# The remaining first-layer units on four 64x64 array tiles, casts moved between steps, four banks in the downsampling

## The edit

The remaining 64 units of a step are no longer one 128x128 matmul over 448 columns into bank 2, but four matmuls over 224 columns on 64x64 tiles of the array: partition half s of `us`, column half x, into the partitions of x of bank 3 + s. Units 0 to 127 go to banks 1 and 2. The four come first in `step_b`, and ScalarE squares them first. Bank 4 is now shared with the output of `step_c`, so `step_b` waits for the copy of bank 4 to `gs`, and `step_c` for the two squares that read it. `he` is laid out by column half, its copies and the matmuls of `step_c` that read it are cut in two.

VectorE's casts (`job_hq`) are called in two parts, of which the first is put a step (SA) or half a step (SB) earlier; one eviction of SA goes behind ScalarE's squares. The downsampling uses banks 4 to 7 in turn, not 4 and 5, and the last job of SA comes two groups earlier in it.

```diff
         def squares(n, par):
-                for k in (0, 2):
-                    a.wait_ge(ma["b"], 3 * n + k // 2 + 2)
-                    nc.scalar.activation(hs[:, par, k // 2, :], ps[:, 1 + k, 0:PW], ACT.Square)\
-                        .then_inc(ma["hs"], 1)
-                a.wait_ge(ma["b"], 3 * n + 4)
-                nc.scalar.activation(he[PAD:128, par, 0, :], ps[PAD:128, 2, 0:PW], ACT.Square)\
-                    .then_inc(ma["hs"], 1)
-                nc.scalar.activation(he[0:PAD, par, 1, :], ps[0:PAD, 2, 0:PW], ACT.Square)\
-                    .then_inc(ma["hs"], 1)
+                a.wait_ge(ma["b"], 3 * n + 2)
+                for x in range(2):
+                    r = slice(PAD * x, PAD * x + PAD)
+                    nc.scalar.activation(he[r, par, x, :, :], ps[r, 3:5, 0:W2], ACT.Square).then_inc(ma["hs"], 1)
+                for k in range(2):
+                    a.wait_ge(ma["b"], 3 * n + k + 3)
+                    nc.scalar.activation(hs[:, par, k, :], ps[:, 1 + k, 0:PW], ACT.Square).then_inc(ma["hs"], 1)
...
             def linear(n, par, first=False):
-                copy(he[PAD:PAD + C1, par, 1, :], us[PAD:PAD + C1, :]).then_inc(ma["ul"], 1)
+                for s in range(2):
+                    i = copy(he[PAD:PAD + C1, par, 0, s, :], us[PAD * s:PAD * s + C1, 0:W2])
+                i.then_inc(ma["ul"], 1)
...
-            def step_b(n):
+            def step_b(n, early=False):
                 p.wait_ge(ma["us"], n + 2)
                 p.wait_ge(ma["hs"], 4 * n + 1)
+                if not early:
+                    p.wait_ge(ma["gs"], n)
+                p.sem_inc(s_apart, 1)
+                for s, x in ((0, 0), (1, 1), (0, 1), (1, 0)):
+                    rows, to = slice(PAD * s, PAD * s + C1), slice(PAD * x, PAD * x + PAD)
+                    i = mm(ps[to, 3 + s, 0:W2], c_w1[rows, 1, to], us[rows, x * W2:(x + 1) * W2], start=True, stop=True)
+                i.then_inc(ma["b"], 1)
                 for s in range(2):
                     rows = slice(PAD * s, PAD * s + C1)
-                    mm(ps[:, 1 + 2 * s, 0:PW], c_w1[rows, 2 * s, :], us[rows, :], start=True, stop=True)\
+                    mm(ps[:, 1 + s, 0:PW], c_w1[rows, 2 * s, :], us[rows, :], start=True, stop=True)\
                         .then_inc(ma["b"], 1)
-                mm(ps[:, 2, 0:PW], c_w1[:, 1, :], us[:, :], start=True, stop=True).then_inc(ma["b"], 1)
...
-            def step_c(n, par):
+            def step_c(n, par, after=True):
                 p.wait_ge(ma["gs"], n + 1)
+                if after:
+                    p.wait_ge(ma["hs"], 4 * n + 7)
                 p.wait_ge(ma["uc"], n + 2)
                 p.wait_ge(ma["ul"], n + 2)
-                p.wait_ge(ma["hs"], 4 * n + 3)
+                p.wait_ge(ma["hs"], 4 * n + 5)
                 for s in range(2):
                     mm(ps[PAD * s:PAD * s + PAD, 4, 0:PW], c_w2q[:, 0, :], hs[:, par, s, :], start=True, stop=False)
-                p.wait_ge(ma["hs"], 4 * n + 5)
-                for s in range(2):
-                    i = mm(ps[PAD * s:PAD * s + PAD, 4, 0:PW], c_w2q[:, 1 + s, :], he[:, par, s, :], start=False, stop=True)
+                for x in range(2):
+                    for s in range(2):
+                        i = mm(ps[PAD * s:PAD * s + PAD, 4, x * W2:(x + 1) * W2], c_w2q[:, 2 - x, :], he[:, par, x, s, :],
+                               start=False, stop=(x == 1))
                 i.then_inc(ma["c"], 1)
...
             def down_f(i, k):
-                if k > 1:
-                    p.wait_ge(ta["x"], i * NG + k)
-                mm(ps[0:H, 4 + k % 2, 0:CG * W], dnT[:, :], zT[:, k % 2, :], start=True, stop=True).then_inc(ta["f"], 1)
+                if k > 3:
+                    p.wait_ge(ta["x"], i * NG + k - 2)
+                mm(ps[0:H, 4 + k % 4, 0:CG * W], dnT[:, :], zT[:, k % 2, :], start=True, stop=True).then_inc(ta["f"], 1)
```

More of the change, by code:

```diff
@@ L182, in build @@
         hs = sb("hs", [128, 2, 2, PW])
-        he = sb("he", [128, 2, 2, PW])
+        he = sb("he", [128, 2, 2, 2, W2])
         gs = sb("gs", [128, PW])
@@ L593, in job_relu, with job_hq @@
             nc.vector.tensor_scalar(h, h, f_b1[:, S["l"], hh:hh + 1], 0.0, ALU.add, ALU.max).then_inc(L["hr"], 1)
-        def job_hq(v, S, n):
+        def job_hq(v, S, n, parts=(0, 1)):
             L = S["L"]
-            for hh in range(2):
+            for hh in parts:
                 v.wait_ge(L["hr"], 2 * n + hh + 2)
@@ L705, in _ @@
         def _(g):
-            for buf in (posb[:, :], pr[:, :, :], xT[:, :, :], qs[:, :, :], ysl[:, :, :], he[:, :, :, :]):
+            for buf in (posb[:, :], pr[:, :, :], xT[:, :, :], qs[:, :, :], ysl[:, :, :], he[:, :, :, :, :]):
                 nc.gpsimd.memset(buf, 0.0).then_inc(s_cm, 1)
@@ L947, in step_uc @@
                 v.wait_ge(ma["us"], n + 2)
-                nc.vector.tensor_copy(he[0:C1, par, 0, :], us[0:C1, :]).then_inc(ma["uc"], 1)
+                for s in range(2):
+                    i = nc.vector.tensor_copy(he[0:C1, par, 1, s, :], us[PAD * s:PAD * s + C1, W2:2 * W2])
+                i.then_inc(ma["uc"], 1)
             def step_gt(n):
@@ L1058, in body @@
                         centers(ks, rn, j, t)
-                    if s == 2 and ks:
-                        job_var(v, rn, ks)
+                    if s == 2:
+                        if ks:
+                            job_var(v, rn, ks)
+                        if j is not None:
+                            job_hq(v, SA, na, (0,))
                     if s == 3:
                         if j is not None:
-                            job_hq(v, SA, na)
+                            job_hq(v, SA, na, (1,))
                         if ks:
@@ L1068, in body @@
                                   nb + 1 if b is not None else None)
+                    if s == 3 and b is not None:
+                        job_hq(v, SB, nb, (0,))
                     if i is not None:
@@ L1080, in body @@
                     if s == 2:
+                        if b is not None:
+                            job_relu(v, SB, nb, 0)
                         if j is not None:
                             job_relu(v, SA, na, 1)
+                    if s == 3:
                         if b is not None:
-                            job_relu(v, SB, nb, 0)
-                    if s == 3:
+                            job_relu(v, SB, nb, 1)
+                            job_hq(v, SB, nb, (1,))
                         if j is not None:
                             job_y(v, SA, na)
-                        if b is not None:
-                            job_relu(v, SB, nb, 1)
-                            job_hq(v, SB, nb)
                     if i is not None:
@@ L1152, in down @@
                                             xr[:, :, k * CG:(k + 1) * CG].rearrange("p a b -> p b a"),
-                                            ps[0:H, 4 + k % 2, 0:CG * W].rearrange("p (b a) -> p b a", b=CG), ALU.add)\
+                                            ps[0:H, 4 + k % 4, 0:CG * W].rearrange("p (b a) -> p b a", b=CG), ALU.add)\
                         .then_inc(ta["x"], 1)
-                    if k == 3:
+                    if k == 1:
                         tail_2(j)
-                    if k == 6:
+                    if k == 4:
                         tail_3(j)
@@ L1355, in body @@
                     if s == 2:
-                        if j is not None:
-                            job_evac_h(a, SA, na, 2)
                         if b is not None:
@@ L1371, in body @@
                             job_square(a, rn, ks, nb + 1 if b is not None and nxt else None)
-                    if s == 2 and ks:
-                        job_std(a, rn, ks)
+                    if s == 2:
+                        if j is not None:
+                            job_evac_h(a, SA, na, 2)
+                        if ks:
+                            job_std(a, rn, ks)
                     if s == 3 and j is not None:
@@ L1419, in down @@
                         .then_inc(ta["ze"], 1)
-                    if j is not None and k == 1:
+                    if j is not None and k == 0:
                         job_square(a, j * ROUNDS + FT + 1, (2, 3))
-                    if j is not None and k == 5:
+                    if j is not None and k == 3:
                         job_std(a, j * ROUNDS + FT + 1, (2, 3))
@@ L1555, in gates @@
                 if conv is not None:
-                    step_b(conv * UT_)
+                    step_b(conv * UT_, early=True)
                 p.wait_ge(ga["csum"], i + 2)
@@ L1575, in gates @@
                 if conv is not None:
-                    step_b(conv * UT_ + 1)
+                    step_b(conv * UT_ + 1, early=True)
                 p.wait_ge(ga["gbc"], i + 2)
@@ L1630, in step @@
                 if left > 0:
-                    step_b(n + 1)
+                    step_b(n + 1, early=first)
                 middle()
@@ L1638, in step @@
```

(9 more changed lines are left out.)

## What the kernel has to compute

```python
def _L1_conv_ref(x, W1, b1, W2, b2, coef):
    xc = jnp.transpose(x, (0, 3, 1, 2))
    xu = _upsample_rfft(xc)                      # 2x in both directions
    h = jnp.transpose(xu, (0, 2, 3, 1))
    h = h @ W1.T + b1                            # 48 -> 192
    h = coef[:, 0] + coef[:, 1] * h + coef[:, 2] * (h * h)
    h = h @ W2.T + b2                            # 192 -> 48
    hc = jnp.transpose(h, (0, 3, 1, 2))
    hl = _lpf_rfft(hc, cutoff=0.5)
    out = hl[:, :, ::2, ::2]                     # back to the input's size
    return jnp.transpose(out, (0, 2, 3, 1))

x = x + _L0_conv_ref(_ln_c(x), ...)              # window attention, gate
t = t + _L0_ffn_ref(_ln_t(t), ...)               # q(relu(q(t) @ q(W1) + b1)) @ q(W2) + b2, in 8-bit and 16-bit floats
x = x + _L1_conv_ref(_ln_c(x), ...)
t = t + _L1_ffn_ref(_ln_t(t), ...)
```

## Where the time went without the edit

| | before |
|---|---|
| median of three runs | 4921.36 us |
| the profiled execution | 4919.85 us |
| its span | 4918.0 us |
| TensorE matmul busy | 4347.8 us (88%) |
| VectorE busy | 3640.5 us (74%) |
| ScalarE busy | 3218.8 us (65%) |
| GpSimd busy | 803.0 us (16%) |
| mean granted clock of TensorE | 0.925 |
| L1593, units 0 to 127: 1792 passes | 470.0 us, mean 602 ns |
| L1595, the remaining units: 896 passes | 469.1 us, mean 606 ns |
| L1604 and L1607, second layer: 1792 passes each | 440.4 and 416.8 us |
| L948 and L1189, copies of `us` into `he`: 448 each | 0.39 us (one seen) and mean 573 ns |

### One profiled run, no edit

How to read it: one execution, slowest core, us unless ns; L and a number is a source line. 1 busy time by engine, 2 the same in 40 slices (tenths; PEclk the granted TensorE clock), 3 DMA queues, 4 the chain that set the end, 5 groups by cost and what they waited for, 6 DMA issues and landing times.

```text
span 4918.0 us, 145877 instructions
## 1 busy us (share of the span) xinstructions
PE 4347.8 (88%) x51000; PEld 2698.7 (55%) x51000; DVE 3640.5 (74%) x6691; ACT 3218.8 (65%) x5966; POOL 803.0 (16%) x1024
## 2 busy tenths in 40 slices
PE   3836899988998999978999889998899898998996
PEld 2715745565555755567455665556555575555554
DVE  4877866786777967778777877778777797775556
ACT  3635667666775767756776667766677576775675
POOL 4101100220002200031101210022100220001014
PEclk9957999988998989989999889998899899999996
DMA  2000000000000000000000000010000000000000
GB/s 55 1 0 1 1 0 0 20 1 2 7 7 25 1 5 7 7 23 0 6 7 7 22 1 7 7 26 2 2 7 7 25 1 4 7 7 5 7 8 23
DMA packets 29172, 43.54 MB, mean 9 GB/s; under 512 B 10632, under 2 KB 24776, under 8 KB 28936
## 3 DMA queue, kind: packets, MB, share of 16 engines
q1 hardware_dynamic: 24624, 40.32, 3.1%
q10 hardware_dynamic: 2744, 0.01, 0.0%
q0 software_dynamic: 1568, 0.03, 0.0%
HBM read 21.05 MB, written 19.27 MB: 8 GB/s over the span
## 4 chain that ended last, share of the span: by engine, by line
PE 59%; DVE 23%; issue 9%; ACT 5%; DVEq 1%; POOL 1%; ACTq 1%; DMA 1%; POOLq 0%; SPq 0%
PE ps L1593 9%; PE ps L1595 9%; PE ps L1584 7%; PE ps L1604 7%; PE ps L1607 6%; PE ps L1623 4%; PE ps L1616 3%; DVE scratch L853 3%; DVE mx L851 3%; DVE ls L857 3%; DVE scratch L844 3%; ACT pr L1226 3%; PE ps L664 2%; PE ps L678 2%; PE ps L682 2%
## 5 line engine op out<-in xcount | busy, mean ns | idle before, releaser
L941 DVE COPY us<-ps 128x448 f32<-128x448 f32 x448 | 279.7, 624 | 472.8 <-PE ps L1584 460.8
L1189 ACT ACTIVATE gs<-ps 128x448 f32<-128x448 f32 x448 | 243.8, 544 | 583.4 <-PE ps L1607 576.3
L1189 ACT ACTIVATE scratch<-ps 128x512 f32<-128x512 f32 (+3 forms) x512 | 398.3, 805 | 205.8 <-PE ps L1513 197.3
L751 POOL COPY ysl<-arena 112x192 f32 (+1 forms) x448 | 164.2, 366 | 2186.2 <-PE ps L1584 2165.8
L1281 ACT ACTIVATE hs<-ps 128x448 f32<-128x448 f32 x896 | 439.6, 547 | 84.2 <-PE ps L1593 79.3
L1593 PE MATMUL ps<-us,c_w 49*128 49x448 f32 x1792 | 470.0, 602 | 9.6 <-DVE us L941 9.4
L1584 PE MATMUL ps<-upT_s,ysl 112*128 112x224 f32 x1792 | 443.3, 371 | 30.9 <-POOL ysl L751 28.5
L1595 PE MATMUL ps<-us,c_w 128*128 128x448 f32 x896 | 469.1, 606 | 0.0
L1604 PE MATMUL ps<-hs,c_w2q 128*64 128x448 f32 x1792 | 440.4, 570 | 0.0
L1607 PE MATMUL ps<-he,c_w2q 128*64 128x448 f32 x1792 | 416.8, 544 | 0.0
L1584 PEld LDWEIGHTS ps<-upT_s,ysl 112*128 112x128 f32 x1792 | 334.1, 196 | 114.5 <-issue 82.7
(11 more groups left out here) (177 smaller groups left out, 9429.2 us busy)
## 6 DMA issues: line engine op xcount, KB each, us to landing
out<-ostage SPq DMA_DIRECT2D x91, 144.0 KB
xi<-in_x SPq DMA_DIRECT2D x24, 504.0 KB
xi<-in_x SPq DMA_DIRECT2D x8, 450.0 KB
out<-ostage SPq DMA_DIRECT2D x91, 19.5 KB
xi<-in_x SPq DMA_DIRECT2D x24, 68.2 KB
out<-xb SPq DMA_DIRECT2D x3, 504.0 KB
out<-ostage SPq DMA_DIRECT2D x91, 4.5 KB
arena<-in_pos ACTq DMA_DIRECT2D x49, 0.2 KB
```

The source lines that it names most:

```text
L941: nc.vector.tensor_copy(us[:, :], ps[:, 0, 0:PW]).then_inc(ma["us"], 1)
L1189: return nc.scalar.activation(dst, src, ACT.Copy)
```

## Forecast, written ahead of the run

TensorE was taken to bound the convolution rounds (busy 24.45 of 24.74 us). Terms: 139 (tiles) + 35 (casts) + 35 (downsampling) - 28 (given back) = 181 us, so 4740, shaded to 4750 us, range 4685 to 4840.

## Timing with the edit

Change in run time: -3.1%.

The changed kernel takes 4769.26 us (median; 4767.37 to 4770.01), the kernel before 4921.31 us beside it: a ratio of 0.9689, interval 0.9677 to 0.9701, so 152 us less. The profiled execution has a span of 4765.5 us against 4918.0, a mean granted clock of 0.924 against 0.925, and TensorE busy for 4223.4 us against 4347.8.

The account below looks back on a forecast made before the run.

Parts of the forecast that it names:

- Four 64x64 tiles overlap: First layer, remaining units: eight passes on four tiles take about 0.48 us instead of 0.86, saving 0.38 us a step.
- the 0.31 us a step of the prediction: Convolution step: 0.38 us saved by the tiles, less 0.07 us for the second layer's extra weight loads.
- What the step gives back: Second step of a round: busy ScalarE and the shared bank's wait keep it from shrinking, 28 us given back.
- 139 - 28 = 111: Convolution: 139 us from 0.31 us net over 448 steps, less 28 us given back in second steps.
- the 0.25 forecast: Second step of a round: can hardly shrink, 0.25 us given back in each of 112 rounds.
- The casts: Convolution: spreading them removes TensorE's wait for VectorE's cast, 5.2 us in one image, some 35 us over eight.
- The downsampling: Four banks there save about 5 us in each of seven images, 35 us.
- both parts named in the prediction: Downsampling: the 3.71 us stall goes, and part of the slow clock behind it, where the matmul pair takes 1.81 us.

## Afterwards

### Why the prediction was right, and where it was off

The prediction was 4750 us (4685 to 4840), faster; 4769 us was measured. The main cause of the 152 us is that TensorE bounded the kernel in the convolution (busy 24.45 of 24.74 us in a round) and three pieces of its stream were taken out or shortened: the matmul of the remaining units, its wait for a cast, and its wait in the downsampling. The convolution became 121 us shorter and the downsampling 37.5. Runs with one half of the change each show it: with the tiles alone the kernel took 4855 us (66 less), with the casts and the four banks alone 4846 us (75 less).

- **Four 64x64 tiles overlap.** Right. The prediction scaled their price from 64x64 tiles in the attention to 0.48 us, and allowed 0.07 us for weight loads in the second layer. Measured: 0.54 us for the tiles, where the matmul they replace took 0.86, and 0.86 instead of 0.85 us for the second layer's part. That the net comes to the 0.31 us a step of the prediction is luck: the tiles cost 0.06 us more than forecast, the second layer 0.06 us less. The Trainium skill, TensorEngine Tiling (Array Packing), Tiling Modes, Key Properties, says that different tiles can load weights and multiply in parallel; the trace agrees, eight passes of 224 columns in 0.54 us, where one pass of 448 columns on the whole array took 0.43.
- **What the step gives back.** This is the term that failed. The prediction subtracted 28 us, all in the second step of a round, because ScalarE would end last there. Beside the moved casts the tiles take 79 us out of the convolution (42 us saved without them, 121 with them), not 139 - 28 = 111. So about 60 us came back: 12 in the first image, 40 in the six middle ones (a round there takes 24.26 us with the casts moved alone and 23.44 with the tiles as well, 0.82 less and not 4 x 0.31 = 1.24) and 8 in the last. The largest pieces that the traces show, together some 36 us, are these; the rest is in smaller ones that no run took apart.
  - The matmul after the first layer. The upsampling takes 0.86 us, not 0.75, where it directly follows a matmul on half of the array's rows (one step of four), and the change put such a matmul last. With only that order turned round in the kernel before, the same 0.86 us appeared, and that kernel took 4944 us (24 us more, part of it in the 128x128 matmul, which took up to 0.95 us there and not 0.86).
  - The shared bank. With only the wait for ScalarE's copy of bank 4 added to the kernel before, it took 4942 us (21 us more). In the changed kernel the wait shows in the first image, in two of four steps: the first layer starts 0.76 us after the step's downsampling matmul (`step_d`) and not 0.51, which makes about 7 us. With that wait alone, a round of a middle image, with feed-forward work between the steps, grew by only 0.11 us.
  - The second step of a round, where ScalarE is busy 5.98 of 6.13 us. It lost about 0.20 us in the middle images, close to the 0.25 forecast, but not by the shared bank: the upsampling starts 0.31 us after the feed-forward matmul ahead of it and not 0.19, and takes 0.84 us and not 0.76. The likely cause of the late start is that it waits for ScalarE's eviction of the second feed-forward stream. In the trace of the changed kernel this eviction ends at 1787.27, after that feed-forward matmul has begun (1787.19), and the upsampling's weights load from 1787.47; in the kernel before it ended 0.45 us ahead of the matmul. Ahead of it on ScalarE stand the copies of `us`, which take 0.79 us in two halves and took 0.57 in one; the prediction allowed 0.1. In the first image, which runs without this stream, the start is 0.19 us as before. No run took the wait away.
- **The casts.** Predicted 35 us, measured 42 us in the convolution with the casts moved and the tiles left out: the fourth step of a round fell from 6.60 to 6.11 us. The prediction took the idle time shown before the waiting matmul (0.29 us a round) for the cost of the wait. From the start of the downsampling matmul ahead of it to its own start it went from 0.87 to 0.41 us, so the wait cost 0.46; the record of the matmul ahead, 0.58 us long, covers the rest. Not foreseen: the 14 rounds of feed-forward work before the first image's convolution are a chain of waits, and the cast now stands in front of the last bias-and-maximum of VectorE (a round there went from 10.71 to 11.12 us). The upsampling of the first image along the other axis, which follows them, begins 7.1 us later (6.2 us with the tiles left out).
- **The downsampling.** Predicted 35 us, measured 37.5, and both parts named in the prediction were there: in one middle image the stall fell from 3.71 to 0.85 us, and the matmuls behind it from 5.96 us at a granted clock of 0.51 to 3.10 us at 1.00. The stall was not shortened at its source, it was covered: VectorE still does the last job of the first stream in the middle of it, but TensorE may now run four groups ahead. No run parts the four banks from the earlier place of that job.

So 181 us were summed and 152 measured, as the tiles came to 79 us instead of 111 while the other two terms, together 70 us predicted, came to 79 less the 7 us at the start. The two errors partly cancelled, so some of the closeness of 4769 to 4750 is luck.

### What to carry to other kernels

When a matmul is made shorter on an engine that bounds the loop, read what follows it from start to start: the next matmul can get longer because its weights are no longer loaded ahead, and a shared bank makes the loop wait for whoever empties it. A large weight load was cheaper behind a matmul over the full rows here (0.75 us against 0.86), though no run tried another order in the changed kernel. Share a bank only where other work stands between its last reader and its next writer: without it the wait cost 0.25 us a step here. Read a wait from start to start too, for the idle time shown (0.29 us here, of 0.46) begins only where the record of the matmul ahead ends. Run the halves of a change by themselves: here the tiles' 66 us and the casts' 75 us did not quite add up to 152, and the traces of the halves showed why: without the moved eviction the tiles waited for ScalarE in one step of four.

### What the runs showed of the hardware that was not expected

- The weight load of a matmul on 112 rows began 0.38 us ahead behind a matmul of 128 rows, and not ahead at all behind one of 49 rows; the matmul then took 0.86 us and not 0.75. The Trainium skill, TensorEngine Tiling (Array Packing), Tiling Modes, Key Properties, says that a change of tiling mode drains TensorE; the trace agrees in direction.
- In the downsampling, beside GpSimd's additions (1.37 us each), two of VectorE's smallest operations took 1.29 us, some six times as long as their neighbours. The timeline of VectorE after:

```profile
2072.20 0.20 DVE L559 RECIPROCAL st<-st 112x8 f32<-112x8 f32 x1
2072.43 0.22 DVE L561 SCALAR_TENSOR_TENSOR st<-st 112x8 f32<-112x8 f32 x1
2072.68 1.29 DVE L563 TENSOR_TENSOR st<-st 112x8 f32<-112x8 f32 x1
2074.01 1.29 DVE L565 SCALAR_TENSOR_TENSOR st<-st 112x8 f32<-112x8 f32 x1
2075.33 1.69 DVE L579 TENSOR_TENSOR xb<-scratch,st 112x384 f32<-112x384 f32 x1
```

Eight elements a partition take 0.20 us with one tensor read (L559), and 1.29 us with two (L563, L565); in a round, without those additions, L563 mostly takes 0.18 us. The same stands in the trace before (1.29 us each), so it is part of the stall that the four banks cover. The Trainium skill, GPSIMD Engine Reference, Specifications, says that GpSimd's SBUF interfaces are shared with VectorE and contended for by VectorE instructions with two SBUF inputs; the rows fit that, though no run took GpSimd's additions away, and L561, with two inputs as well, took 0.22 us.
